# One eight-core kernel: another order of work in the fused scan, in the start and the tile turns of two feed-forwards, and in the load of Q's and K's weights

### What does this kernel compute?

```python
x = x + 0.5 * ffn0(layernorm(x))      # "f0a": gelu(x W1' + b1) W2' + b2, hidden width 4096;
                                      # W1', W2' = weights + scale * outer products of tokens 1..16
x = x + attention(layernorm(x))       # one head of width 1024, rotary, causal
x = x + 0.5 * ffn0(layernorm(x))      # "f0b"
x = x + 0.5 * spectral(layernorm(x))  # real(ifft(fft(x) @ w)) + bias
x = x + mamba(layernorm(x))           # in-projection, convolution, state scan, gate, RMS norm,
                                      # out-projection; t = y / sqrt(1 + y*y); t @ W_nl + b_nl
x = x + 0.5 * spectral(layernorm(x))
```

### What was edited?

In the fused scan: TensorE issues the exponent of chunk n+1 between the turn of n-5 and the first spectral half instead of between the out-projection's halves; the last part of y comes behind the first turn of the gated tile; and the turn of B and C comes ahead of the second spectral half. ScalarE's second exponential (exp_e) moves ahead of the copies of turned tiles. GpSimd makes M before the four low parts of the state, and the root of the norm comes later. VectorE takes the statistics of chunk n-4 in the middle of the step instead of those of n-3 at its end.

In both feed-forwards: tiles 2 and 3 of x go to places in W2's buffer that are empty then, and are loaded behind tiles 0 and 1; the 16 tokens are copied by GpSimd before they are stored, so that ScalarE waits for the copy and not for the store; in the blocks, a tile is turned and copied between the two halves of an output tile instead of behind both.

In the projections: the 4 MB of Q's and K's weights are loaded at the start of phase_qkv instead of at the end of f0a.

```diff
+        self.eo = self.w2[0:32, 24 * 1024:25 * 1024]
+        self.eo_cp = Sig(g, tag + "_eo_copy", 1)
+        self.x_in = [dma_sig(g, tag + f"_x_load_two{i}", 1) for i in range(2)]
+        self.ln.x_of, self.ln.ready = self.x_of, self.x_ready
...
+    def x_of(self, t):
+
+        if t in (2, 3):
+            return self.w2[:, (16 + 2 * t) * 1024:(18 + 2 * t) * 1024].bitcast(F32)
+        return self.ln.slot(t)
+
+    def x_ready(self, t):
+        if t in (2, 3):
+            return self.x_in[t - 2](0)
+        return self.ln.loaded[t % 2](t // 2 if t < 2 else t // 2 - 1)
...
-        for t in range(8):
+        self.ln.root(h, 0)
+        self.ln.root(h, 1)
+        h.wait_ge(*self.ln.normed(0))
+        h.tensor_copy(self.eo, self.ln.xn[0:32, 0:1024]).then_inc(*self.eo_cp.inc)
+        h.wait_ge(*self.eo_cp(0))
+        for t in range(2, 8):
...
@@ -467,14 +487,16 @@
 
         ln.load(h, 0)
         ln.load(h, 1)
+        h.dma_start(out=self.sc[:, :], in_=dr["scale_pp"]).then_inc(*self.small[1].inc)
+        for t in (2, 3):
+            h.dma_start(out=self.x_of(t), in_=self.src[t * 128:(t + 1) * 128, :]
+                        ).then_inc(*self.x_in[t - 2].inc)
         h.dma_start(out=self.b1[:, :], in_=dr["b1_pp"]).then_inc(*self.small[0].inc)
-        h.dma_start(out=self.sc[:, :], in_=dr["scale_pp"]).then_inc(*self.small[1].inc)
-        for n in range(6):
+        for n in range(8):
             weights(n)
-        ln.load(h, 2)
-        ln.load(h, 3)
-        h.dma_start(out=dr["eo_hbm"], in_=ln.xn[1:17, 0:1024]).then_inc(*self.eo_out.inc)
-        for n in range(6, 64):
+        h.wait_ge(*self.eo_cp(0))
+        h.dma_start(out=dr["eo_hbm"], in_=self.eo[1:17, :]).then_inc(*self.eo_out.inc)
+        for n in range(8, 64):
             weights(n)
...
@@ -585,10 +607,10 @@
                                       self.w2[:, k * 1024 + half * 512:k * 1024 + half * 512 + 512],
                                       start=(k == 0), stop=(k == 31))
                     mm.then_inc(*self.o_mm.inc)
-                if b < 7:
-                    if b == 1 and i == 0:
-                        h.wait_ge(*self.o_add(3, 1))
-                    ln.turn(h, b * 4 + 4 + i, 6 + i % 2)
+                    if b < 7 and half == 0:
+                        if b == 1 and i == 0:
+                            h.wait_ge(*self.o_add(3, 1))
+                        ln.turn(h, b * 4 + 4 + i, 6 + i % 2)
...
-        h.wait_ge(*self.eo_out(0))
+        h.wait_ge(*self.eo_cp(0))
         ln.normal(h, 2)
...
-        ln.stats(h, 0)
-        ln.stats(h, 1)
+        for t in range(4):
+            ln.stats(h, t)
...
         copy(1)
-        ln.stats(h, 2)
-        ln.stats(h, 3)
...
-                if 0 < b < 7:
-                    copy(t + 4)
+                    if 0 < b < 7 and half == 0:
+                        copy(t + 4)
...
-    wqk, wvs, wpj = late
+    wvs, wpj = late
 
     def load(h, to):
         for m in range(8):
@@ -727,8 +747,6 @@
                         [:, :, m * 128:(m + 1) * 128]).then_inc(*wvs.inc)
         h.dma_start(out=to[:, 24576:32768].rearrange("p (k d) -> p k d", k=8),
                     in_=g.dr["wprojt"].rearrange("(k p) d -> p k d", p=128)).then_inc(*wpj.inc)
-        h.dma_start(out=to[:, 0:16384].rearrange("p (k d) -> p k d", k=8),
-                    in_=g.dr["wqkt"].rearrange("(k p) d -> p k d", p=128)).then_inc(*wqk.inc)
...
+    wload = [dma_sig(g, "qkv_w_load", 1)] + wload
...
         def _(h):
+            h.dma_start(out=wqk.rearrange("p (k d) -> p k d", k=8),
+                        in_=dr["wqkt"].rearrange("(k p) d -> p k d", p=128)).then_inc(*wload[0].inc)
...
-                if 0 <= n - 4 < NC:
-                    ln.root(h, n - 4)
...
+                if n + 1 < NC:
+                    make_m(n + 1)
+                if 0 <= k < NC:
                     h.wait_ge(*x_sc(k))
                     h.tensor_tensor(x_of(k), x_of(k), bnl[:, :], op=ALU.add).then_inc(*x_pre.inc)
+                if 0 <= n - 4 < NC:
+                    ln.root(h, n - 4)
 
 
                 if n + 1 < NC:
+                    h.wait_ge(*m_done(n + 1))
                     if n > 0:
                         h.wait_ge(*root(n - 1, 1))
-                    else:
-                        h.wait_ge(*m_done(0))
-                    if n == 1:
-                        h.wait_ge(*hbd(0))
                     if n >= 4:
                         h.wait_ge(*ln.rooted(n - 4, 2))
                     if n >= 5:
                         h.wait_ge(*x_b(n - 5))
                     if n >= 3:
                         h.wait_ge(*x_pre(n - 3))
-                    low(n + 1, 0)
-                    low(n + 1, 1)
-                    h.wait_ge(*s_lo(n + 1, 1))
-                    make_m(n + 1)
-                    h.wait_ge(*m_done(n + 1))
-                    low(n + 1, 2)
-                    low(n + 1, 3)
+                    for q in range(4):
+                        low(n + 1, q)
                     h.wait_ge(*s_lo(n + 1, 3))
                 if n < NC:
                     q = ss[:, n:n + 1]
@@ -2262,13 +2278,16 @@
                 if xt:
                     turn_round(("xt", n - 5, 0))
                     ln.turn(h, n - 5, 2, 1)
...
+                if nxt:
+                    exponent(n + 1)
                 if f:
                     spectral(n - 6, 0)
                 if n < NC:
                     y(n, 2)
-                    y(n, 3)
                 if 0 <= n - 1 < NC:
                     turn_g(n - 1, 0)
+                if n < NC:
+                    y(n, 3)
                 if o:
                     out_proj(n - 2, 0)
                 if n < NC - 1:
@@ -2276,8 +2295,6 @@
                     update(n, 1)
                 if 0 <= n - 1 < NC:
                     turn_g(n - 1, 1)
-                if nxt:
-                    exponent(n + 1)
                 if o:
                     out_proj(n - 2, 1)
                 if n < NC - 1:
@@ -2285,10 +2302,10 @@
                     update(n, 3)
                 if nl:
                     turn_t(n - 3)
+                if n + 2 < NC:
+                    turn_bc(n + 2)
                 if f:
                     spectral(n - 6, 1)
-                if n + 2 < NC:
-                    turn_bc(n + 2)
                 if nl:
                     nonlin(n - 3, 0)
                     nonlin(n - 3, 1)
@@ -2384,6 +2401,8 @@
                     h.activation(out=xl[:, (k % 2) * 1024:(k % 2) * 1024 + 1024],
                                  in_=ps[2][:, :].bitcast(BF16),
                                  func=AF.Identity).then_inc(*ln.copied.inc)
+                if n + 1 < NC:
+                    exp_e(n + 1)
                 if 0 <= n - 1 < NC:
                     turned(n - 1, 0)
...
-                if n + 1 < NC:
-                    exp_e(n + 1)
...
                     gated(n, 3)
+                if 0 <= n - 4 < NC:
+                    ln.stats(h, n - 4)
                 if nxt:
...
                 if nl:
                     residual(n - 3, 0)
                     residual(n - 3, 1)
-                    ln.stats(h, n - 3)
```

More of the change, by code:

```diff
@@ L2599, in build_program @@
         x0, xa, xb = g.dr["x0"], g.dr["xa_hbm"], g.dr["xb_hbm"]
-        wload = [g.keep(dma_sig(g, f"projection_load{i}", n)) for i, n in enumerate((1, 8, 1))]
+        wload = [g.keep(dma_sig(g, f"projection_load{i}", n)) for i, n in enumerate((8, 1))]
         with g.room():
```

### What does the profiler show before the change?

The page is one execution under the profiler, slowest core; times in us unless marked ns, Lnnn a source line. Parts: engine busy times, 40 slices in busy tenths (PEclk is TensorE's granted clock), DMA queues, the critical chain, the costliest instruction groups (busy, mean ns, idle before and its releaser), DMA issues. The chain is left out here.

```text
span 4598.6 us, 69091 instructions; the slowest of 8 cores (4573.5 to 4598.6 us)
## 1 busy us (share of the span) xinstructions
PE 4236.6 (92%) x24076; PEld 2103.3 (46%) x24076; DVE 1762.0 (38%) x3210; ACT 1500.2 (33%) x2289; POOL 1385.4 (30%) x1307
## 2 busy tenths in 40 slices
PE   6999999989997999799999999899989967888888
PEld 2444444434443444344444444444456644444444
DVE  5411111016554454471111110344245545666664
ACT  3222222212321222222222221444334445555554
POOL 1111111115452332012111111433100027777785
PEclk8999999999998999899999999999999978999999
DMA  7611111173326532282111112733222153222221
GB/s 220 188 57 58 57 59 55 42 135 117 114 99 197 186 133 80 80 287 89 55 55 55 56 55 97 177 117 136 83 69 65 47 161 109 81 94 90 81 95 60
DMA packets 175517, 470.35 MB, mean 102 GB/s; under 512 B 34480, under 2 KB 59056, under 8 KB 174544
## 3 DMA queue, kind: packets, MB, share of 16 engines
q1 hardware_dynamic: 149056, 430.01, 27.9%
q0 software_dynamic: 26128, 35.93, 4.2%
HBM read 342.76 MB, written 140.18 MB: 105 GB/s over the span
## 5 line engine op out<-in xcount | busy, mean ns | idle before, releaser
L554 PE MATMUL p<-sb_f0a_xlt,sb_low 128*128 128x512 bf16 x2048 | 450.6, 382 | 20.0 <-DVE sb_low L654 11.4
L554 PE MATMUL p<-sb_f0b_xlt,sb_mamba_xlt 128*128 128x512 bf16 x2048 | 449.9, 381 | 16.0 <-DVE sb_f0b_xlt L625 8.5
L583 PE MATMUL p<-sb_f0a_w,sb_f0a_ht 128*128 128x512 bf16 x1792 | 390.8, 379 | 3.8 <-DVE sb_f0a_xr L687 3.8
L583 PE MATMUL p<-sb_f0b_w,sb_f0b_ht 128*128 128x512 bf16 x1792 | 390.8, 379 | 3.0 <-DVE sb_f0b_xr L687 3.0
L609 ACT ACTIVATE sb_f0a_ht<-p,sb_f0a_b 128x512 bf16<-128x512 f32 x256 | 175.9, 687 | 522.6 <-PE p L554 522.6
L609 ACT ACTIVATE sb_f0b_ht<-p,sb_f0b_b 128x512 bf16<-128x512 f32 x256 | 176.0, 687 | 514.8 <-PE p L554 514.8
L554 PEld LDWEIGHTS p<-sb_f0a_xlt,sb_low 128*128 128x128 bf16 x2048 | 200.4, 98 | 266.3 <-issue 31.6
L554 PEld LDWEIGHTS p<-sb_f0b_xlt,sb_mamba_xlt 128*128 128x128 bf16 x2048 | 200.4, 98 | 261.4 <-issue 25.7
L583 PEld LDWEIGHTS p<-sb_f0a_w,sb_f0a_ht 128*128 128x128 bf16 x1792 | 174.5, 98 | 211.6 <-issue 4.5
L583 PEld LDWEIGHTS p<-sb_f0b_w,sb_f0b_ht 128*128 128x128 bf16 x1792 | 174.4, 98 | 211.0 <-issue 3.7
L1125 PE MATMUL p<-sb_kt,sb_sm_q 128*128 128x512 bf16 (+3 forms) x1152 | 243.3, 369 | 19.3 <-DMA sb_sm_q<-q_hbm 19.3
(11 more groups left out here) (281 smaller groups left out, 6728.6 us busy)
## 6 DMA issues: line engine op xcount, KB each, us to landing
sb_sd_xs<-xs_hbm SPq DMA_DIRECT2D x32, 560.0 KB, 4.3
sb_f0a_ln_xin<-x SPq DMA_DIRECT2D x32, 512.0 KB, 6.1
sb_f0a_xr<-x SPq DMA_DIRECT2D x32, 512.0 KB, 5.8
xa_hbm<-sb_f0a_xr SPq DMA_DIRECT2D x32, 512.0 KB, 2.9
sb_qkv_ln_xin<-xa_hbm SPq DMA_DIRECT2D x32, 512.0 KB, 3.5
sb_sm_x<-xa_hbm SPq DMA_DIRECT2D x32, 512.0 KB, 5.6
xb_hbm<-sb_sm_x SPq DMA_DIRECT2D x32, 512.0 KB, 3.2
sb_sm_fold_w<-dft_w SPq DMA_DIRECT2D x32, 512.0 KB, 7.7
```

The source lines that it names most:

```text
L554: mm = h.matmul(ps[n % 4][:, :], self.w1[:, k * 4096 + ht * 128:k * 4096 + ht * 128 + 128], xl[:, k * 512:(k + 1) * 512], start=(k == 0), ...
L583: mm = h.matmul(ps[4 + half][:, :], self.ht[:, k * 512 + i * 128:k * 512 + i * 128 + 128], self.w2[:, k * 1024 + half * 512:k * 1024 + hal ...
```

### How long did it take before?

| what | value |
|---|---|
| time, median of 3 runs | 4756.15 us (4595.47 to 4781.61) |
| the profiled execution: its own time | 4600.18 us |
| its span, slowest core (3) | 4598.6 us; the cores 4573.5 to 4598.6 us |
| busy in the span: TensorE, VectorE, ScalarE, GpSimd | 92%, 38%, 33%, 30% |
| the fused scan | about 3740 to 4598 us |
| its out-projection, L2201, two groups of 16 matmuls per step | one step takes 24.55 us in the middle of the scan (4230.99 to 4255.54) |
| f0b, first product of the hidden layer, L554: idle of TensorE before it | 16.0 us, of which 8.5 after waits for the copy of turned tiles, L625 |
| f0a's last matmul ends, and phase_qkv's first begins | 967.97 us, 986.31 us |

### What was expected?

The prediction took TensorE, busy 92% of the span, to bound the kernel. Gains of 42 + 20 + 15 + 12 = 89 us of 4600 gave 4511 us; as part may return as waits, it predicted 4520 us, range 4470 to 4680.

### What happened to the run time?

New time over old: 1.0072, so slower.

The changed kernel takes 1.0072 times the time of the one before, 95% interval 1.0043 to 1.0101. Its profiled execution takes 4628.1 us (span 4626.6 us, slowest core 7) against 4600.18 us (span 4598.6 us, core 3). The plain medians, 4776.58 us and 4756.15 us, hold executions in which the cores of a die ran at a lower clock; the ratio and all that follows leave these, or the cores of such a die, out.

A forecast was written before the change was run, and what follows sets the result against it.

The forecast's parts named there:

- The scan wins 42 us: Scan: three TensorE waits, 2.6 us a step, filled by exponent and turns; 1.6 us a step kept, 42 us in 26 steps.
- GpSimd is busy 19.3 us of each 24.55 us step: Scan: GpSimd, busy 362 of 460 us, was claimed to still fit into a step of 23 us.
- The strongest way to slower: Scan: low parts queue behind M, bias and root on GpSimd; with VectorE's contention 3 us a step, 96 us, about 4650 us.
- The feed-forwards' starts win 20 us: Both feed-forwards' starts: tiles 2 and 3 there early, so folding and first hidden matmul begin earlier; 10 us each, 20 in all.
- The turns of tiles between the halves of an output tile win 15 us: Both feed-forwards: turning between halves removes most of the 8.5 us of waits for the last turned tile in each; 15 us.
- Without the load of 4 MB of weights ahead of their barrier the projections win 12 us: Projections' start: an 18.3 us wait shrinks without 4 MB of loads, 12 us won; weights have 34 us of folding to arrive.

### Why was the prediction wrong?

The forecast was 4520 us, a gain of 89 us less something for new waits; the measured time of the profiled execution is 4628.1 us, a loss of 28. The stated range reached 4680 us, but only for the spread of single runs, and the way to slower that the prediction priced at 4650 us was another one. That the time stayed within 2% is no merit of the reasoning: a loss of 57 us in the scan, which was not foreseen, and a gain of 35 us ahead of it set each other off in part.

The main cause of the outcome: in the scan GpSimd now makes the matrix M right ahead of adding a bias, so that two long tensor_tensor instructions (2.35 and 2.80 us) stand back to back exactly where VectorE must form its weighted B, also a tensor_tensor with both inputs in SBUF, ahead of the growth of the state. VectorE's 1.3 to 1.9 us became 3.9 us, the growth of the state behind it started 2.3 us late, and TensorE waited 3.4 us in each of 27 steps and ran its next matmuls at a low clock. The scan from its first to its last turn of B and C went from 734.2 to 791.6 us. With M alone moved back to its old place on GpSimd, this stretch took 699.5 us and the kernel 4523.0 and 4557.0 us in two executions; with all else as changed, that one move is worth 92 us of the stretch. It takes both orders to lose them: with M left in its new place and VectorE's growth put ahead of the weighted B, the stretch took 699.5 us as well.

Point by point (no run takes the changes ahead of the scan one by one; what is said of them are differences of start times on core 7, before and after):

- *The scan wins 42 us, since the moved exponent and turns fill three waits of 2.6 us a step, and about 1 us comes back at the turn of t.* The mechanism was right, and so nearly was its size. With only TensorE's and ScalarE's new orders in the scan the wait at the turn was 1.2 us, a step 23.3 to 23.5 us (forecast: about 23) and the gain of the stretch 31.3 us (702.9 against 734.2 us, where 42 were forecast). In the changed kernel it was more than lost again.
- *GpSimd is busy 19.3 us of each 24.55 us step, so it still fits into 23.* This is the step that failed. It added up GpSimd's load and asked whether it would become the bottleneck, and put the price of M's new place at nothing. GpSimd did not become the bottleneck: it sat idle for 2.3 us ahead of M and 3.9 us between the low parts of the state. What mattered was what its instructions run beside: the held-up weighted B made the growth 2.3 us late, and TensorE's wait at the turn of t was 3.4 us instead of the 1.2 us measured without M's new place, in each of 27 steps. The profile before held the hint, the weighted B in 1.88 us beside a tensor_scalar of 2.85 us and the bias in a place where VectorE had nothing to do, but the prediction did not ask what M would meet in its new place.
- *The strongest way to slower: on GpSimd the low parts of the state queue behind M, the bias and the root, and with VectorE's contention a step grows by 3 us.* The size was near (2.5 us a step) and contention of the two engines was named, but the path was another: TensorE's waits for the low parts do not appear. The contention fell on VectorE's weighted B, and TensorE waited for a bank that hung on VectorE's growth. The nearness of the size is luck.
- *The feed-forwards' starts win 20 us.* The first matmul of the hidden layer came 9.4 us earlier in the first feed-forward. In the second it came 29.8 us earlier, 7.1 us more than the last score matmul of attention ahead of it (22.7 us). Together 16.5 us.
- *The turns of tiles between the halves of an output tile win 15 us.* The waits for the copy of turned tiles fell from 8.4 us in each feed-forward to 1.9 and 1.7 us. In the first feed-forward the last matmul came 19.2 us earlier, 9.8 us more than its start; in the second only 2.6 us were added (its last matmul moved from 2865.0 to 2832.6 us, its first from 1943.5 to 1913.7), while TensorE's waits for folded weights grew from 6.8 to 10.2 us. About 12 us together.
- *Without the load of 4 MB of weights ahead of their barrier the projections win 12 us, and the weights have 34 us to arrive.* The first half came as said: the projections' first matmul came 31.0 us earlier (985.7 to 954.7), the last one of the stage ahead 19.2 us, so 11.8 us were won. The second half failed: the load took 39.2 us beside the first tiles of x, which now took 11.2 us in the median to land instead of 3.3. The first Q and K product came late enough not to wait for the weights, but the turns of x ahead of it waited 8.3 and 3.1 us, the clock was 0.89 (0.93 in the like stretch before, on core 3), and by that product only 18.1 us of the 31.0 were left, 1.1 less than the stage ahead had brought. That term comes out at zero. That the weights' load made the tiles late is read from their landing times; no run shows it alone.

The earlier stages thus brought 30 us on core 7 (37 us in the mean of eight cores) of the 47 forecast, the scan cost 57 where 42 were to be won, and its tail 5 more.

The Trainium skill's page "SBUF — State Buffer" says, in "Who interferes with whom", that a VectorE instruction with two SBUF inputs contends with a GpSimd instruction that reads SBUF, and calls the pair of ports that the two share an exclusive lock. By that rule a part that waits must end about its own length, 0.68 us, after GpSimd's instruction. The trace agrees for tensor_tensor on both: each part of the weighted B that was held up ended 0.55 us after GpSimd's instruction, and GpSimd's bias in turn took 2.80 instead of 2.35 us behind VectorE's first part. It does not agree for GpSimd's tensor_scalar: in the kernel before, both parts of the weighted B (1.88 us) ran and ended inside one such instruction of 2.85 us, the first in 1.28 us, the second in 0.68. There the measurement decides.

### What carries over to other kernels?

Before an instruction is moved on GpSimd, look in the timeline at what VectorE does at its new time: two tensor_tensor instructions of the two engines, each with both inputs in SBUF, did not overlap here, and one that is off the critical path can hold up one that is on it. Asking whether an engine still has time is not enough. When a wait stays as long after one piece of the chain was taken out, look at what stretched in its place; here the piece behind grew by what was removed, and its end gave away the other engine. And a load that leaves one crowded stretch must be checked against the transfers it joins.

### What did the runs show of the hardware?

- A bf16 tensor_tensor of VectorE, 128x512, took 0.68 us alone and 2.66 and 2.83 us beside tensor_tensor instructions of GpSimd on 128x1024 elements that had begun before it, ending 0.55 us after them in both cases. Where VectorE's began 0.04 us ahead, it took 0.68 us and GpSimd's 2.85 instead of 2.35 us. VectorE's statistics beside such an instruction of GpSimd kept their time (1.27 us for two), and so did a tensor_tensor of VectorE with one input in PSUM (0.69 us).
- After TensorE had waited 3.4 us in a step, the granted clock in the 8 us behind the wait was 0.79 (between its levels of 1.2 and 2.4 GHz) and eight matmuls took 3.56 us instead of 1.9; behind a wait of 1.17 us they took 1.90 us at a clock of 1.00. So 1.7 of the 27.05 us of a slow step were clock:

```profile
3976.00:3984.00 8.00, 8.00 (x37) 3.43 (x36) 4.21 (x11) 5.09 (x8) 5.60 (x6) 0.79 0.28 83
```
